# A third buffer for both split expert weights, laid over the sent rows, and an expert tile loop that ends with a tile of half width

## The chip, the cores and the metric

The kernel runs on one core of a Trainium2 chip. Its engines are TensorE (PE: matmuls, and its weight loads as PEld), VectorE (DVE), ScalarE (ACT), GpSimd (POOL) and SyncE (SP, which issues most of the DMAs). The metric is the device time of one execution in microseconds (us), as the median of several runs; less is better.

## The reference: what is computed

Four layers run one after the other over x, 128 batches of 64 nodes with 128 features (8192 tokens). Each adds its result of the layer-normed x to x.

```
x = x + L0_gnn(layernorm(x), adj, ...)     # two graph products, then LSTMs over windows of 1 to 4 nodes
x = x + L0_ffn(layernorm(x), ...)          # one of 32 small experts for each token
x = x + L1_gnn(layernorm(x), adj, ...)     # eigenvectors of a graph Laplacian, products with U and its transpose
x = x + L1_ffn(layernorm(x), ...)          # two of 8 experts for each token, 128 -> 512 -> 128
```

The change touches the last layer, L1_ffn:

```
gate_logits = xf @ Wg + bg
top_w, top_i = jax.lax.top_k(gate_logits, 2); top_w = softmax(top_w)
for e in range(8):
    h = gelu(xf @ W1[e] + b1[e])                       # 128 x 512 weights
    out = out + w_dense[:, e:e + 1] * (h @ W2[e] + b2[e])   # 512 x 128 weights
```

## The kernel before, in words

**Routing.** While the third layer still runs, the normed rows of its tokens are put together in an SBUF tensor XROW (16 tiles of 4 blocks of 132 floats a partition). GpSimd sends each row twice (128 indirect DMAs, line 558) into the DRAM array `slots`, which holds the rows of each expert side by side. When the last has landed, XROW is no longer needed; at the very end of the kernel its first 32 KB a partition serve as YIN, the input buffers of the last stage.

**The expert loop.** The 16384 rows (8192 tokens, two choices) are cut into TILES1 = 39 tiles: FULLS = 32 of 512 rows and HALVES = 7 of half width, 256 rows, so that no expert needs more than what is left over rounded up to a half tile. The order is fixed when the program is built: RUN = 4 full tiles and then one half tile, so tiles 4, 9, 14, 19, 24, 29 and 34 are half, and the loop ends with the full tiles 35 to 38. Which expert and which rows a tile is for is worked out on the chip and stands in a table TAB. The table has 40 places, one for each full and half tile of 8 runs; the last place is not used.

**The weights.** Each weight of an expert is split into a high and a low part (`wsplit` in DRAM). For each tile SyncE loads W1T (512 KB) and W2T (512 KB), each into one of two buffers (`k % 2`), the biases BT (4 KB, four buffers) and the rows XR (264 KB, three buffers; half of it for a half tile). Tile k's weights are always loaded anew. One pass of the loop on SyncE is: wait until the first products (`hid`) of tile k-2 are done, load W1T for tile k; load BT for k; wait and load XR for k+2; wait until the second products (`used`) of tile k-2 are done, load W2T for tile k.

**TensorE in a tile.** For each of the C1 = 4 columns c of the hidden layer come three matmuls with W1T (lines 1892 to 1894: high by high, low by high, high by low), and three pieces later three with W2T. After the first column XR of the next tile is turned (line 1827, into XH by ScalarE and XL by VectorE, line 1374), and once a tile the result of an earlier one is turned back. ScalarE does the gelu of each piece twice (HIDH and NX, lines 1590 and 1591) and VectorE takes the difference HIDL (line 1418).

**Giving back.** VectorE weights the turned result of a tile (line 1398 into BACK, a part of NXT with two buffers) and GpSimd scatters it to `shares_out` with one indirect DMA for each 128 rows (line 565): 4 for a full tile, 2 for a half one, 142 in all. When those of the last two tiles have landed, SyncE loads both shares of all tokens into YIN, VectorE adds them to X, and SyncE stores the output (lines 449 to 459).

```
for k in range(TILES1):
    if k >= 2:
        sp.wait_ge(S["f1", "hid"], C1 * (k - 1))
        load_weights(k, 0)
    ...
    if k >= 2:
        sp.wait_ge(S["f1", "used"], C1 * (k - 1))
    if k >= 1:
        load_weights(k, 1)
```

Of the kernel before, what the change touches and what calls it, by code (L numbers as in the profile page):

```python
# [13 lines left out]
F32 = mybir.dt.float32  # L14
BF16 = mybir.dt.bfloat16
F32R = mybir.dt.float32r
# [73 lines left out]
def build(nc, xT, xrows, adj, adjT, wg, bg0, bg1, wihT, whhT, bih, bhh, rwT, rb, f0w1, f0b1, f0w2, f0b2,  # L90
          g1w, g1b1, g1b2, wgate, bgate, f1w1, f1w2, f1b, out):
    with ExitStack() as ctx:
# [16 lines left out]
        NXT = sb("NXT", [P, GROUP, TILE])  # L109
        XROW = sb("XROW", [P, NT, 4, ROW_F])  # L110
        YIN = XROW[:, :, :, :].rearrange("p t q c -> p (t q c)")[:, 0:4 * 4 * TILE]\
# [98 lines left out]
        ADJT = sb("ADJT", [NODES, NODES])  # L210
        mix_zero = sem("mix_zero")
        WLOADS = [
# [63 lines left out]
        for st, names in (("g0", "sum sq sd rec wgm wgc y1 y1s m1 g y2 y2s m2 out"),  # L276
                          ("f0", "res " + LN + "kept lg lgs small oh ohT nots flags hid act o fin relu room bank out"),
                          ("g1", "mean cent sq var sd rec y1 y1s m1 g y2 y2s m2"),
                          ("f1", "xo mean sd rec rows nxt nxts lg lgs small oh rank ranked slots sent split kept0 kept1 side prefill table "
                                  "xr0 xr1 xr2 w10 w11 w20 w21 bt0 bt1 bt2 bt3 xT xh xl gs tanh idx hid act low used yf back "  # L280
                                  "out added0 added1 yin0 yin1 yin2 yin3 pair fin stored")):
            for n in names.split():
                S[st, n] = sem(f"{st}_{n}")
        L = {(p, n): sem(f"lstm{p}_{n}") for p in range(1, SKIPS + 1) for n in ("gate", "act", "fc", "c", "tc", "h")}
        stored = sem("stored")
        block = ctx.enter_context(nc.Block())
# [35 lines left out]
        def natural(t, n=1):  # L322
            return (NX, CX)[t // 4 % 2][:, t % 4:t % 4 + n, :]

        def parts(k):
            return (HALF_TILE if k % (RUN + 1) == RUN else TILE) // P

# [22 lines left out]
        def _(sp):  # L350
# [13 lines left out]
            for dst, src in GLOADS:  # L364
                sp.dma_start(dst, src).then_inc(ld_g, 16)
            sp.wait_ge(mix_zero, 1)
            for r in range(2):
# [17 lines left out]
            for e in range(E1):  # L385
                sp.wait_ge(S["f1", "split"], 4 * (e + 1))
                sp.dma_start(wsplit[0, e], W1T[:, e % 2, :, :].bitcast(F32)).then_inc(S["f1", f"kept{e % 2}"], 16)
                sp.dma_start(wsplit[1, e], W2T[:, e % 2, :, :].bitcast(F32)).then_inc(S["f1", f"kept{e % 2}"], 16)
            sp.dma_start(bsplit.rearrange("e p k -> p e k"), B1[:, :, :]).then_inc(S["f1", "side"], 16)

# [5 lines left out]
            sp.wait_ge(S["f1", "table"], 1)  # L396
            for r in range(2):
                sp.wait_ge(S["f1", f"kept{r}"], 32 * E1 // 2)
            sp.wait_ge(S["f1", "side"], 16)
            def load_weights(k, w):  # L400
                e = sp.value_load(TAB[0:1, 1, k:k + 1], min_val=0, max_val=E1 - 1)
                sp.dma_start((W1T, W2T)[w][:, k % 2, :, :].bitcast(F32),
                             wsplit[w, bass.ds(e, 1), :, :, :].rearrange("e p a h -> (e p) a h"))\
                  .then_inc(S["f1", f"w{w + 1}{k % 2}"], 16)

            def load_side(k):
                e = sp.value_load(TAB[0:1, 1, k:k + 1], min_val=0, max_val=E1 - 1)
                sp.dma_start(BT[:, k % 4, :], bsplit[bass.ds(e, 1), :, :].rearrange("e p k -> (e p) k"))\
                  .then_inc(S["f1", f"bt{k % 4}"], 16)
# [6 lines left out]
            def load_rows(k):  # L416
                if k >= 3:
                    sp.wait_ge(S["f1", "xT"], k - 2)
                    sp.wait_ge(S["f1", "idx"], k - 2)
                first = sp.value_load(TAB[0:1, 0, k:k + 1], min_val=0, max_val=SLOT_ROWS - TILE)  # L420
                sp.dma_start(XR[:, k % 3, 0:parts(k), :],
                             slots[bass.ds(first, parts(k) * P), :].rearrange("(p q) c -> p q c", q=parts(k)))\
                  .then_inc(S["f1", f"xr{k % 3}"], 16)

            load_rows(0)
            load_rows(1)
            for k in range(TILES1):
                if k >= 2:
                    sp.wait_ge(S["f1", "hid"], C1 * (k - 1))
                    load_weights(k, 0)  # L430
                if k >= 4:
                    sp.wait_ge(S["f1", "yf"], k - 3)
                    sp.wait_ge(S["f1", "idx"], k - 3)
                if k >= 1:
                    load_side(k)
                if k + 2 < TILES1:
                    load_rows(k + 2)
                if k >= 2:
                    sp.wait_ge(S["f1", "used"], C1 * (k - 1))
                if k >= 1:  # L440
                    load_weights(k, 1)

# [24 lines left out]
        def _(pool):  # L467
# [11 lines left out]
            g.drain().then_inc(consts, 1)  # L479
            g.nop().then_inc(mix_zero, 1)  # L480
            g.memset(before_b[:, :], 1.0)
# [4 lines left out]
            g.memset(PAD[:, :, TOKEN:TOKEN + 1], NO_TOKEN)  # L486
            for numbers, step, first, apart in ((tile_in_turn, 1, 0, [[1, HALVES + 1]]),
                                                (tile_whole, 1, FULLS, [[1, (HALVES + 1) // 2], [0, 2]]),
                                                (tile_row, TILE, FULLS * TILE, [[HALF_TILE, HALVES + 1]])):
                g.iota(numbers[:, :, 0:RUN], [[step * RUN, HALVES + 1], [step, RUN]], base=0, channel_multiplier=0,  # L490
                       allow_small_or_imprecise_dtypes=True)
                g.iota(numbers[:, :, RUN], apart, base=first, channel_multiplier=0, allow_small_or_imprecise_dtypes=True)
# [1107 lines left out]
        def _(pe):  # L1600
# [306 lines left out]
            for j in range(C1 * TILES1 + 6):  # L1907
                k, c = j // C1, j % C1
                if k < TILES1:
                    if c == 0:  # L1910
                        pe.wait_ge(S["f1", "xl"], k + 1)
                        pe.wait_ge(S["f1", f"w1{k % 2}"], 16 * (k // 2 + 1))
                    if j >= 3:
                        pe.wait_ge(S["f1", "act"], j - 2)
                    cols = slice(c * P, (c + 1) * P)
                    w = wide_of(k)
                    product(PS[:, 1 + j % 3, w], W1T[:, k % 2, 0, cols], W1T[:, k % 2, 1, cols], XH[:, k % 2, w], XL[:, k % 2, w],
                            True, True).then_inc(S["f1", "hid"], 1)
                    if c == 0 and k + 1 < TILES1:
                        turn_tile(k + 1)  # L1920
                i = j - LAG
                if 0 <= i < C1 * TILES1:
                    k, c = i // C1, i % C1
                    cols = slice(c * P, (c + 1) * P)
                    if c == 0:
                        pe.wait_ge(S["f1", f"w2{k % 2}"], 16 * (k // 2 + 1))
                        if k >= 2:
                            pe.wait_ge(S["f1", "yf"], k - 1)
                    pe.wait_ge(S["f1", "low"], i + 1)
                    w = wide_of(k)  # L1930
                    product(PS[:, 4 + k % 2, w], W2T[:, k % 2, 0, cols], W2T[:, k % 2, 1, cols],
                            HIDH[:, i % RING, w], HIDL[:, i % RING, w], c == 0, c == C1 - 1).then_inc(S["f1", "used"], 1)
# [41 lines left out]
```

## Time and profile before

| | |
|---|---|
| time of the runs, median | 1574.49 us (3 runs, 1574.31 to 1575.48) |
| time of the profiled execution | 1573.91 us |
| its span, first to last instruction | 1572.1 us |
| PE busy | 1266.0 us (81%) |
| DVE busy | 1195.6 us (76%) |
| ACT busy | 663.2 us (42%) |
| POOL busy | 361.7 us (23%) |
| expert loop, first product to last scatter issued | 1279.65 to 1534.49 us |
| last stage (loads of the shares, sums, stores) | 1534.49 to 1572.1 us |

The busy shares are averages over stages with different limits. The change touches the span only from about 1274 us on, so the profile is read there by stretches and by single instructions. A matmul's recorded end is modelled and lies over the start of the next, so the time that TensorE gives away is read from the distance of two starts: 512 columns follow each other every 0.23 us and 256 columns every 0.12 us when nothing waits.

### The profile page before, as it was taken

The numbers are of one execution on the slowest core, as the hardware profiler recorded it, in microseconds if no ns is written. First come the engines' busy times: TensorE is split into PE (matmuls) and PEld (weight loads), VectorE is DVE, ScalarE is ACT, GpSimd is POOL, SyncE is SP. The second block draws the span as 40 slices with busy tenths as digits, with TensorE's granted clock in tenths as the row PEclk, the third lists the DMA queues.
The fourth block names the chain that finished last, engine by engine and source line by source line (L and its number), as shares of the span: only waits on it lengthen the run. The fifth ranks groups of instructions, "written<-read, shape, count | busy, mean of one in ns | idle before, by whom it ended". The sixth has DMA issues, their size and how long they took to land.

```text
span 1572.1 us, 20858 instructions
## 1 busy us (share of the span) xinstructions
PE 1266.0 (81%) x4794; PEld 788.3 (50%) x4794; DVE 1195.6 (76%) x6237; ACT 663.2 (42%) x1364; POOL 361.7 (23%) x392
## 2 busy tenths in 40 slices
PE   4767766898877888797999999998888249999970
PEld 3656653343444333476333333337777237778850
DVE  7888887988888789644999997873666627777764
ACT  2333323744454443321333333323444138888850
POOL 1000000000000003313600000010677725665560
PEclk8555556999999888888999999998889669999995
DMA  9339920000000000000400000000111147877749
GB/s 352 100 117 352 354 73 0 0 0 1 1 0 0 1 1 0 1 0 27 189 1 0 0 0 0 1 0 3 44 54 54 54 143 242 257 251 245 258 153 324
DMA packets 82056, 143.65 MB, mean 91 GB/s; under 512 B 17184, under 2 KB 58176, under 8 KB 80928
## 3 DMA queue, kind: packets, MB, share of 16 engines
q1 hardware_dynamic: 73312, 124.59, 23.9%
q0 software_dynamic: 8640, 17.97, 3.2%
q8 instruction: 29, 0.48, 0.1%
q14 instruction: 75, 0.61, 0.1%
HBM read 75.39 MB, written 67.07 MB: 91 GB/s over the span
## 4 chain that ended last, share of the span: by engine, by line
PE 60%; DVE 24%; POOL 5%; ACT 4%; issue 4%; DMA 2%; SPq 1%; ACTq 0%; POOLq 0%; DVEq 0%
PE PS L1799 8%; PE PS L1789 7%; PE PS L1736 6%; PE PS L1729 6%; PE PS L1892 4%; POOL slots L558 4%; PE PS L1893 4%; PE PS L1894 4%; PE PS L1791 3%; PE PS L1827 2%; PE PS L1672 2%; PE PS L1837 2%; PE PS L1768 1%; ACT SQ L1495 1%; PE PS L1613 1%
## 5 line engine op out<-in xcount | busy, mean ns | idle before, releaser
L1729 PE MATMUL PS<-Hh,WL 128*128 x504 | 213.6, 574 | 40.2 <-ACT CX L1495 20.5
L1729 PEld LDWEIGHTS PS<-Hh,WL 128*128 128x128 f32 x504 | 100.3, 202 | 147.7 <-issue 134.2
L520 POOL TENSOR_TENSOR X<-X,Hh 128x512 f32<-128x512 f32 x16 | 26.1, 1668 | 631.5 <-DVE Hh L1026 631.5
L565 POOL DMA_INDIRECT shares_out<-NXT,SEND x142 | 142.7, 1005 | 119.5 <-DVE NXT L1398 75.8
L1532 ACT ACTIVATE CX<-PS,B 128x512 f32<-128x512 f32 x128 | 87.3, 686 | 189.0 <-PE PS L1791 188.9
L1736 PE MATMUL PS<-NX,WL 128*128 128x512 f32 (+1 forms) x288 | 123.5, 575 | 29.1 <-DVE NX L1026 29.1
L558 POOL DMA_INDIRECT slots<-XROW,SLOT x128 | 123.4, 964 | 87.2 <-DVE SLOT L1275 46.5
L1799 PE MATMUL PS<-CX,W 128*128 128x512 f32 x256 | 141.9, 641 | 0.0
L1418 DVE TENSOR_TENSOR HIDL<-NX,HIDH 128x512 fp32r<-128x512 f32 (+1 forms) x156 | 98.9, 639 | 50.3 <-ACT NX L1591 50.1
L1789 PE MATMUL PS<-Hh,W 128*128 (+1 forms) x256 | 133.2, 602 | 1.2 <-ACT WL L1513 0.9
L1590 ACT ACTIVATE HIDH<-PS,BT 128x512 fp32r<-128x512 f32 (+1 forms) x156 | 101.6, 651 | 37.8 <-PE PS L1894 30.4
L1495 ACT ACTIVATE CX<-PS,BLS 128x512 f32<-128x512 f32 (+1 forms) x126 | 76.4, 635 | 96.1 <-PE PS L1736 62.5
L1495 ACT ACTIVATE SQ<-PS,BLS 128x512 f32<-128x512 f32 (+1 forms) x126 | 76.7, 639 | 69.4 <-PE PS L1736 60.2
L1736 PEld LDWEIGHTS PS<-NX,WL 128*128 128x128 f32 x288 | 57.7, 205 | 90.9 <-issue 41.5
L1591 ACT ACTIVATE NX<-PS,BT 128x512 f32<-128x512 f32 (+1 forms) x156 | 100.7, 645 | 0.0
L1672 PE MATMUL PS<-QB,YQ 64*128 64x64 f32 (+42 forms) x128 | 38.8, 391 | 70.2 <-DVE QB L847 68.2
L1444 ACT ACTIVATE sc<-sc,eps_c 128x1 f32<-128x1 f32 (+1 forms) x63 | 18.6, 294 | 172.8 <-DVE sc L819 169.9
L541 POOL TENSOR_TENSOR X<-X,SQ 128x512 f32 x16 | 20.3, 1271 | 266.1 <-ACT SQ L1538 266.1
L1789 PEld LDWEIGHTS PS<-Hh,W 128*128 128x128 f32 x256 | 46.7, 190 | 63.8 <-issue 63.3
L1672 PEld LDWEIGHTS PS<-QB,YQ 64*128 64x128 f32 x128 | 30.3, 293 | 86.2 <-DVE QB L847 83.2
L1892 PE MATMUL PS<-XH,W1T 128*128 128x512 f32 (+1 forms) x156 | 63.6, 408 | 8.4 <-issue 6.4
L1634 PE MATMUL PS<-MIX_A,SQ 128*128 128x128 f32 x256 | 63.7, 429 | 8.2 <-DVE SQ L607 7.6
(495 smaller groups left out, 2996.0 us busy)
## 6 DMA issues: line engine op xcount, KB each, us to landing
slots<-LG SPq DMA_DIRECT2D x30, 1188.0 KB, 15.5
W1T<-wsplit SPq DMA_DIRECT2D x39, 512.0 KB
W2T<-wsplit SPq DMA_DIRECT2D x39, 512.0 KB, 4.2
XR<-slots SPq DMA_DIRECT2D x32, 264.0 KB
XROW<-shares_out SPq DMA_DIRECT2D x16, 512.0 KB, 7.9
X<-xT SPq DMA_DIRECT2D x4, 1024.0 KB, 9.6
W<-f1w SPq DMA_DIRECT2D x2, 2048.0 KB, 12.3
wsplit<-W1T SPq DMA_DIRECT2D x8, 512.0 KB, 2.7
```

The lines of the kernel that those rows point to most:

```text
L558: g.indirect_dma_start(slots, bass.IndirectOffsetOnAxis(ap=SLOT[:, h, j:j + 1], axis=0), XROW[:, h * G1 + u, q, :], None).then_inc(S["f1", ...
L565: g.indirect_dma_start(shares_out, bass.IndirectOffsetOnAxis(ap=SEND[:, k % SENDS, q:q + 1], axis=0), BACK[:, k % 2, q * P:(q + 1) * P], N ...
L1418: v.tensor_tensor(HIDL[:, j % RING, w], NX[:, j % RING, w], HIDH[:, j % RING, w].bitcast(F32), ALU.subtract)\
L1495: last = a(GT[u][:, k, 0:cols], PS[:, 4 * u + k, 0:cols], ACT.Tanh if k == 2 else ACT.Sigmoid, bias=BLS[:, p - 1, k:k + 1])
L1590: a(HIDH[:, j % RING, w], PS[:, 1 + j % 3, w], ACT.Gelu, bias=BT[:, k % 4, c:c + 1])
L1591: a(NX[:, j % RING, w], PS[:, 1 + j % 3, w], ACT.Gelu, bias=BT[:, k % 4, c:c + 1]).then_inc(S["f1", "act"], 1)
L1672: mm(PS[:, 0, i:NODES], YQ[:, 0:1].broadcast_to([NODES, P]), QB[0:NODES, i:], start=True, stop=True)\
L1729: ins = mm(wide(PS[:, 4 * u + k, :], p), WIH[:, p - 1, k, :], window(p, i, u, t), start=True, stop=(t == 0))
L1736: mm(wide(PS[:, 4 * u + k, :], p), WHH[:, p - 1, k, :], wide(HS[:, u, :], p), start=False, stop=True).then_inc(L[p, "gate"], 1)
L1789: mm(PS[:, k % 4, :], W10[:, c, :], Hh[:, tok(g * GROUP + u)], start=True, stop=False)
L1799: mm(PS[:, 4 + u, :], W20[:, c, :], CX[:, j % 4, :], start=(c == 0), stop=False)\
L1892: mm(out, wh, xh, start=start, stop=False)
```

## The change

Three things are changed. First, XROW's space gets a second use: an 8 KB a partition tensor RS3 is laid over its start, as third buffer of W1T (its first half) and of W2T (its second half). The buffers are now taken in turn by `k % 3`, and SyncE's loop loads the weights of tile k when the products of tile k-3 are done. XR keeps its three buffers and is now loaded for k+1 in the pass of k. Second, the order of tiles: the half place of the first run is left out instead of the one of the last (`place(k)`), so that the loop begins with 8 full tiles, the half tiles are 8, 13, 18, 23, 28, 33 and 38, and the last tile is half. The numbers of the table that GpSimd writes at the start are turned round to fit. Third, some semaphores and one no-op of GpSimd are saved, which the new ones need.

```diff
-        XROW = sb("XROW", [P, NT, 4, ROW_F])
+        with ExitStack() as rows_sent:
+            XROW = rows_sent.enter_context(nc.sbuf_tensor("XROW", [P, NT, 4, ROW_F], F32))
+        RS3 = sb("RS3", [P, 4, TILE], F32R)
+        REST = sb("REST", [P, NT * 4 * ROW_F - 4 * TILE])
...
+        def split_weights(w, k):
+            spare = RS3[:, 2 * w:2 * w + 2, :]
+            return (W1T, W2T)[w][:, k % 3, :, :] if k % 3 < 2 else spare
+
+        def place(k):
+            return k if k < RUN else k + 1
+
         def parts(k):
-            return (HALF_TILE if k % (RUN + 1) == RUN else TILE) // P
+            return (HALF_TILE if place(k) % (RUN + 1) == RUN else TILE) // P
...
-            sp.wait_ge(mix_zero, 1)
+            sp.wait_ge(consts, 1)
...
             load_rows(0)
             load_rows(1)
-            for k in range(TILES1):
-                if k >= 2:
-                    sp.wait_ge(S["f1", "hid"], C1 * (k - 1))
-                    load_weights(k, 0)
+            load_side(1)
+            load_weights(1, 1)
+            load_rows(2)
+            for k in range(2, TILES1):
+                if k >= 3:
+                    sp.wait_ge(S["f1", "hid"], C1 * (k - 2))
+                load_weights(k, 0)
                 if k >= 4:
                     sp.wait_ge(S["f1", "yf"], k - 3)
                     sp.wait_ge(S["f1", "idx"], k - 3)
-                if k >= 1:
-                    load_side(k)
-                if k + 2 < TILES1:
-                    load_rows(k + 2)
-                if k >= 2:
-                    sp.wait_ge(S["f1", "used"], C1 * (k - 1))
-                if k >= 1:
-                    load_weights(k, 1)
+                load_side(k)
+                if k + 1 < TILES1:
+                    load_rows(k + 1)
+                if k >= 3:
+                    sp.wait_ge(S["f1", "used"], C1 * (k - 2))
+                load_weights(k, 1)
...
-            for numbers, step, first, apart in ((tile_in_turn, 1, 0, [[1, HALVES + 1]]),
-                                                (tile_whole, 1, FULLS, [[1, (HALVES + 1) // 2], [0, 2]]),
-                                                (tile_row, TILE, FULLS * TILE, [[HALF_TILE, HALVES + 1]])):
+            for numbers, step, first, apart in ((tile_in_turn, 1, HALVES, [[-1, HALVES + 1]]),
+                                                (tile_whole, 1, FULLS + HALVES // 2, [[-1, (HALVES + 1) // 2], [0, 2]]),
+                                                (tile_row, TILE, FULLS * TILE + HALVES * HALF_TILE, [[-HALF_TILE, HALVES + 1]])):
...
-                        pe.wait_ge(S["f1", f"w1{k % 2}"], 16 * (k // 2 + 1))
+                        pe.wait_ge(S["f1", f"w1{k % 3}"], 16 * (k // 3 + 1))
```

How the order moves is seen at two places. On SyncE, early in the expert loop, before: the load of XR for tile 4 (a half tile), then W2T for tile 2, then W1T for tile 3. TENSOR_LOAD reads the tile's entry of the table and carries the wait.

```order
L420 TENSOR_LOAD TAB [waits f1_idx,f1_xT]
L420 ISA x2
L421 ISA
L421 DMA XR<-slots 128x264
L401 TENSOR_LOAD TAB [waits f1_used]
L401 ISA x2
L402 ISA
L402 DMA W2T<-wsplit 128x1024
L401 TENSOR_LOAD TAB [waits f1_hid]
L401 ISA x2
L402 ISA
L402 DMA W1T<-wsplit 128x1024
```

The same place now: the load of XR for tile 4 (now full), then W2T for tile 3, then W1T for tile 4.

```order
L427 TENSOR_LOAD TAB [waits f1_idx,f1_xT]
L427 ISA x2
L428 ISA
L428 DMA XR<-slots 128x528
L408 TENSOR_LOAD TAB [waits f1_used]
L408 ISA x2
L409 ISA
L409 DMA W2T<-wsplit 128x1024
L408 TENSOR_LOAD TAB [waits f1_hid]
L408 ISA x2
L409 ISA
L409 DMA W1T<-wsplit 128x1024
```

The succession and its waits are the same; both weights behind the same XR are those of one tile later.

On TensorE, the end of the loop before: the last W1T products of tile 38, its first W2T products, and the turns back (NXT) of tiles 37 and 38.

```order
L1892 MATMUL PS<-XH,W1T 128x512
L1893 MATMUL PS<-XH,W1T 128x512
L1894 MATMUL PS<-XL,W1T 128x512
L1892 MATMUL PS<-HIDH,W2T 128x512
L1893 MATMUL PS<-HIDH,W2T 128x512
L1894 MATMUL PS<-HIDL,W2T 128x512
...
L1827 MATMUL PS<-ident,NXT 128x128 x4
...
L1827 MATMUL PS<-ident,NXT 128x128 x4
```

The same place now; RS3 is the third buffer.

```order
L1899 MATMUL PS<-XH,RS3 128x256
L1900 MATMUL PS<-XH,RS3 128x256
L1901 MATMUL PS<-XL,RS3 128x256
L1899 MATMUL PS<-HIDH,RS3 128x256
L1900 MATMUL PS<-HIDH,RS3 128x256
L1901 MATMUL PS<-HIDL,RS3 128x256
...
L1834 MATMUL PS<-ident,NXT 128x128 x4
...
L1834 MATMUL PS<-ident,NXT 128x128 x2
```

The matmuls of the last tile have 256 columns instead of 512, its turn back has two pieces instead of four, and GpSimd issues two scatters for it instead of four; the tile of number 4 has grown from half to full in turn. The numbers of instructions of the loop are the same in sum.

## Rows read from the trace of the kernel before

**Rows 1.** The page: span, and the chain that ended last by engine.

```profile
span 1572.1 us, 20858 instructions
...
PE 60%; DVE 24%; POOL 5%; ACT 4%; issue 4%; DMA 2%; SPq 1%; ACTq 0%; POOLq 0%; DVEq 0%
```

**Rows 2.** Busy time by stretch: us, PE, PEld, DVE, ACT, POOL, clock, DMA, GB/s.

```profile
1310.62:1341.98 31.36, 29.95 (x156) 24.28 (x157) 24.11 (x61) 25.96 (x50) 18.02 (x19) 1.00 0.80 247
...
1464.16:1493.82 29.66, 29.64 (x157) 24.43 (x157) 23.24 (x59) 25.45 (x49) 15.75 (x16) 1.00 0.77 251
...
1513.31:1534.49 21.18, 9.61 (x46) 7.06 (x44) 8.95 (x20) 5.92 (x11) 15.33 (x16) 0.78 0.22 71
1534.49:1572.10 37.61, 0.00 (x0) 0.00 (x0) 19.61 (x16) 0.00 (x0) 0.00 (x1) 0.50 0.96 337
```

**Rows 3.** TensorE's waits, 1272 to 1515 us: total, times, longest.

```profile
PE PS L1892 <- issue: 6.4, 9, 1.1
PE PS L1892 <- DVE XL L1374: 2.0, 2, 1.4
PE PS L1892 <- DMA W2T<-wsplit: 0.2, 1, 0.2
```

**Rows 4.** Timeline of TensorE in the expert loop: start, duration, instruction, idle before.

```profile
1304.78 0.28 PE L1892 MATMUL PS<-XH,W1T 128*128 128x256 f32 x1
...
1310.62 0.47 PE L1892 MATMUL PS<-XH,W1T 128*128 128x512 f32 x1 [0.79 <-issue]
...
1341.98 0.47 PE L1892 MATMUL PS<-XH,W1T 128*128 128x512 f32 x1 [1.05 <-issue]
...
1347.53 0.50 PE L1892 MATMUL PS<-XH,W1T 128*128 128x512 f32 x1
...
1353.87 0.40 PE L1892 MATMUL PS<-XH,W1T 128*128 128x512 f32 x1
...
1360.35 0.40 PE L1892 MATMUL PS<-XH,W1T 128*128 128x512 f32 x1
...
1366.60 0.28 PE L1892 MATMUL PS<-XH,W1T 128*128 128x256 f32 x1
...
1488.90 0.28 PE L1892 MATMUL PS<-XH,W1T 128*128 128x256 f32 x1
...
1493.54 0.28 PE L1894 MATMUL PS<-HIDL,W2T 128*128 128x256 f32 x1
1493.82 0.47 PE L1892 MATMUL PS<-XH,W1T 128*128 128x512 f32 x1
...
1498.93 0.50 PE L1892 MATMUL PS<-HIDH,W2T 128*128 128x512 f32 x1 [0.15 <-DMA W2T<-wsplit]
...
1506.83 0.40 PE L1892 MATMUL PS<-XH,W1T 128*128 128x512 f32 x1
```

**Rows 5.** Timeline of SyncE's queue: issues of weight loads.

```profile
1305.42 0.34 SPq L402 DMA_DIRECT2D W1T<-wsplit  x1
...
1493.86 0.34 SPq L402 DMA_DIRECT2D W2T<-wsplit  x1
```

**Rows 6.** Timeline of VectorE: the XL of tile 11, and the last weighting.

```profile
1346.79 0.68 DVE L1374 TENSOR_TENSOR XL<-PS,XH 128x512 fp32r<-128x512 f32 x1
...
1525.79 0.69 DVE L1398 TENSOR_TENSOR NXT<-PS,WSIDE 128x512 f32<-128x512 f32 x1 [2.65 <-DMA shares_out<-NXT,SEND]
```

**Rows 7.** Timeline of GpSimd: scatters of the result.

```profile
1492.89 0.96 POOL L565 DMA_INDIRECT shares_out<-NXT,SEND  x1 [2.46 <-issue]
...
1498.07 1.47 POOL L565 DMA_INDIRECT shares_out<-NXT,SEND  x1 [0.30 <-issue]
...
1514.16 0.95 POOL L565 DMA_INDIRECT shares_out<-NXT,SEND  x1 [3.61 <-DVE NXT L1398]
...
1519.66 0.96 POOL L565 DMA_INDIRECT shares_out<-NXT,SEND  x1 [0.73 <-DVE NXT L1398]
...
1533.54 0.95 POOL L565 DMA_INDIRECT shares_out<-NXT,SEND  x1 [0.30 <-issue]
```

More of the change, by code:

```diff
@@ L210, in build @@
         ADJT = sb("ADJT", [NODES, NODES])
-        mix_zero = sem("mix_zero")
         WLOADS = [
@@ L278, in build @@
                           ("g1", "mean cent sq var sd rec y1 y1s m1 g y2 y2s m2"),
-                          ("f1", "xo mean sd rec rows nxt nxts lg lgs small oh rank ranked slots sent split kept0 kept1 side prefill table "
-                                  "xr0 xr1 xr2 w10 w11 w20 w21 bt0 bt1 bt2 bt3 xT xh xl gs tanh idx hid act low used yf back "
+                          ("f1", "xo mean sd rec rows nxt nxts lg lgs small oh rank ranked slots sent split kept0 kept1 prefill table "
+                                  "xr0 xr1 xr2 w10 w11 w12 w20 w21 w22 bt0 bt1 bt2 bt3 xT xh xl gs tanh idx hid act low used yf back "
                                   "out added0 added1 yin0 yin1 yin2 yin3 pair fin stored")):
@@ L283, in build @@
                 S[st, n] = sem(f"{st}_{n}")
-        L = {(p, n): sem(f"lstm{p}_{n}") for p in range(1, SKIPS + 1) for n in ("gate", "act", "fc", "c", "tc", "h")}
-        stored = sem("stored")
+        L = {(p, n): sem(f"lstm{p}_{n}") for p in range(1, SKIPS + 1) for n in ("gate", "act", "fc", "c", "tc", "h") if p > 1 or n != "fc"}
         block = ctx.enter_context(nc.Block())
@@ L388, in _ @@
                 sp.dma_start(wsplit[1, e], W2T[:, e % 2, :, :].bitcast(F32)).then_inc(S["f1", f"kept{e % 2}"], 16)
-            sp.dma_start(bsplit.rearrange("e p k -> p e k"), B1[:, :, :]).then_inc(S["f1", "side"], 16)
+            sp.dma_start(bsplit.rearrange("e p k -> p e k"), B1[:, :, :]).then_inc(S["f1", "kept0"], 16)
             sp.wait_ge(mixes_ready, 1)
@@ L396, in _ @@
             sp.wait_ge(S["f1", "table"], 1)
-            for r in range(2):
-                sp.wait_ge(S["f1", f"kept{r}"], 32 * E1 // 2)
-            sp.wait_ge(S["f1", "side"], 16)
+            sp.wait_ge(S["f1", "kept0"], 32 * E1 // 2 + 16)
+            sp.wait_ge(S["f1", "kept1"], 32 * E1 // 2)
             def load_weights(k, w):
-                e = sp.value_load(TAB[0:1, 1, k:k + 1], min_val=0, max_val=E1 - 1)
-                sp.dma_start((W1T, W2T)[w][:, k % 2, :, :].bitcast(F32),
+                e = sp.value_load(TAB[0:1, 1, place(k):place(k) + 1], min_val=0, max_val=E1 - 1)
+                sp.dma_start(split_weights(w, k).bitcast(F32),
                              wsplit[w, bass.ds(e, 1), :, :, :].rearrange("e p a h -> (e p) a h"))\
-                  .then_inc(S["f1", f"w{w + 1}{k % 2}"], 16)
+                  .then_inc(S["f1", f"w{w + 1}{k % 3}"], 16)
             def load_side(k):
-                e = sp.value_load(TAB[0:1, 1, k:k + 1], min_val=0, max_val=E1 - 1)
+                e = sp.value_load(TAB[0:1, 1, place(k):place(k) + 1], min_val=0, max_val=E1 - 1)
                 sp.dma_start(BT[:, k % 4, :], bsplit[bass.ds(e, 1), :, :].rearrange("e p k -> (e p) k"))\
@@ L419, in load_rows @@
                     sp.wait_ge(S["f1", "idx"], k - 2)
-                first = sp.value_load(TAB[0:1, 0, k:k + 1], min_val=0, max_val=SLOT_ROWS - TILE)
+                first = sp.value_load(TAB[0:1, 0, place(k):place(k) + 1], min_val=0, max_val=SLOT_ROWS - TILE)
                 sp.dma_start(XR[:, k % 3, 0:parts(k), :],
@@ L479, in _ @@
             g.drain().then_inc(consts, 1)
-            g.nop().then_inc(mix_zero, 1)
             g.memset(before_b[:, :], 1.0)
@@ L1916, in _ @@
                     w = wide_of(k)
-                    product(PS[:, 1 + j % 3, w], W1T[:, k % 2, 0, cols], W1T[:, k % 2, 1, cols], XH[:, k % 2, w], XL[:, k % 2, w],
+                    product(PS[:, 1 + j % 3, w], split_weights(0, k)[:, 0, cols], split_weights(0, k)[:, 1, cols], XH[:, k % 2, w], XL[:, k % 2, w],
                             True, True).then_inc(S["f1", "hid"], 1)
@@ L1925, in _ @@
                     if c == 0:
-                        pe.wait_ge(S["f1", f"w2{k % 2}"], 16 * (k // 2 + 1))
+                        pe.wait_ge(S["f1", f"w2{k % 3}"], 16 * (k // 3 + 1))
                         if k >= 2:
@@ L1930, in _ @@
                     w = wide_of(k)
-                    product(PS[:, 4 + k % 2, w], W2T[:, k % 2, 0, cols], W2T[:, k % 2, 1, cols],
+                    product(PS[:, 4 + k % 2, w], split_weights(1, k)[:, 0, cols], split_weights(1, k)[:, 1, cols],
                             HIDH[:, i % RING, w], HIDL[:, i % RING, w], c == 0, c == C1 - 1).then_inc(S["f1", "used"], 1)
```

## The prediction

> **What bounds the kernel now.** I began with the page's chain [rows 1]: TensorE has 60% of it, but over all stages, and the change touches one stage only. So I cut the expert loop into stretches at the first product of every fifth tile, the one behind a half tile [rows 2]. The reader is to see two things there. In 1310.62 to 1341.98 (tiles 5 to 9) PE is busy for 29.95 of 31.36 us with its clock at 1.00, ACT for 25.96, DVE for 24.11 and POOL for 18.02: TensorE sets the pace. And the same work takes 31.36 us in one stretch and 29.66 in another, so some time is given away, a different amount each time. In 1513.31 to 1534.49, from the first product of the last tile to the last scatter, PE is busy for 9.61 of 21.18 us and POOL for 15.33: there GpSimd's scatters are the path. In the last 37.61 us neither works, and the DMA share is 0.96.
>
> The list of TensorE's waits [rows 3] says what it waits for: 6.4 us in 9 waits before the first W1T product of a tile, put down to "issue", that is to nothing the profile can name; 2.0 us for XL, both near the loop's start; 0.2 us for a W2T load. The timeline [rows 4] places them: 0.79 and 1.05 us idle before tiles 5 and 10, both right behind a half tile.
>
> I take the unnamed releaser to be the W1T load. SyncE issues that of tile 5 at 1305.42 [rows 5], and the product starts at 1310.62 [rows 4]: 5.20 us. The one wait that the profile does name a load for is W2T of tile 35, issued at 1493.86 [rows 5] and used at 1498.93 [rows 4]: 5.07 us, nearly the same, so the two waits look alike. The load of W1T for tile k can be issued only when the products with W1T of tile k-2 are done, about when tile k-1 starts. A full tile lasts some 6.4 us and hides 5.2; a half tile doesn't.
>
> **The third buffer.** In SyncE's program the loads keep their places and their waits and each weight is that of one tile later. So XR, BT and POOL's scatters meet the same queue as before, and W1T and W2T have the time of one more tile: 5.2 us of load against at least 4.8 + 5.6 us of two tiles. All waits on weights should go. What they cost, from the starts of first products [rows 4]:
> - Tiles 10 to 13 took 5.55, 6.34, 6.48 and 6.25 us (1341.98, 1347.53, 1353.87, 1360.35, 1366.60) with no idle time before a first product. Tile 34, a half one, took 1493.82 - 1488.90 = 4.92; its last product started 0.28 before the next tile's where 0.12 is usual, so 4.76 without a wait. A run of five without waits: 24.62 + 4.76 = 29.38 us.
> - From tile 5 to tile 35 are six runs: 1493.82 - 1310.62 = 183.20, less 6 x 29.38 = 176.28: 6.92 us.
> - Tile 4: 1310.62 - 1304.78 = 5.84, less 4.76: 1.08 us.
> - Tiles 35 and 36: 1506.83 - 1493.82 = 13.01, less 5.55 + 6.34: 1.12 us.
>
> Together 9.12 us. This is more than the 6.6 us of rows 3 because recorded ends lie over the wait's beginning. The true value lies between those two if my clean run is a lucky one, so the removed waits are worth 6.6 to 9.1 us; I take 9.12, since the run of 29.66 us was in fact seen whole.
>
> The loads at the loop's start change too: W2T for tile 1 and W1T for tile 2 go out some microseconds earlier, behind the XR of tiles 0 and 1. The XR of tile 0, for which all wait, is still issued first. I cost this at nothing; were the cover not there, XR of tile 1 could be late by the 1.2 us by which two issues move at most. The table's numbers, the saved no-op and the merged semaphores lie long before, off the path: nothing.
>
> **The half tile at the end.** Tile 37 is now preceded by 31 full and 6 half tiles instead of 30 and 7. A full tile between full ones takes (6.34 + 6.48) / 2 = 6.41 us; a half one adds 29.38 - 4 x 6.41 = 3.74. So tile 37 starts 2.67 us later for this and 9.12 us earlier for the waits: at 1500.38 instead of 1506.83.
>
> From there the scatters decide [rows 7]. Those of tile 35 began at 1514.16, 7.33 us behind the start of tile 37; now at 1507.71. From 1519.66 to 1533.54 POOL issued 12 scatters, 11 steps of 1.262 us, without a wait. The scatters of tiles 35 to 38 were 16 with one wait of 0.73 us (0.43 over the usual 0.30 between two) and will be 14. Is POOL kept busy? Tile 36's began 5.50 us behind tile 35's; the first two columns of tile 38 are half now, 6 matmuls shorter by 0.11 us each, so its result comes 4.8 us behind, and 4 scatters last 5.05. Yes, just. The last weighting waited 2.65 us for a buffer that a scatter frees [rows 6] and still had its result 3 us before POOL came to it; that order stays. The last scatter then ends at 1507.71 + 13 x 1.262 + 0.95 = 1525.07 instead of 1534.49: 9.42 us earlier. If POOL does wait between tiles 35 and 36 as before, 9.0. The landing and the last stage keep their 37.61 us.
>
> **Sum.** Between 9.0 and 9.4 I take 9.2 us. The profiled execution took 1573.91 us, span and 1.8 us around it; the new one should take 1564.7. It lies 0.58 below the median of the runs shown, so the median to expect is 1574.49 - 9.2 = 1565.3 us. Of it about 7.6 is the third buffer's and 1.6 the end's (worked out under the second rival), and the second only because POOL, not PE, ends the loop.
>
> **Rivals.**
> - XL takes the place of the load. Behind a half tile XL is tight: that of tile 11 ended at 1346.79 + 0.68 = 1347.47 [rows 6] and the product started at 1347.53 [rows 4]. It comes 5.5 us after the start of tile 10, a price already in my 5.55. But in front of tile 10 ACT and DVE had 1.05 us of idle time to catch up, and without it they may start behind. Against it: tile 35 had almost no wait before it and the run of 29.66 was seen, and ACT is busy for 25.96 of 31.36. If it holds, 0.5 to 1 us comes back behind each of six half tiles: 3 to 6 us, and 1568.3 to 1571.3.
> - The waits are not loads. "Issue" names nobody; a sequencer that is slow at the change of tile would look the same. Then only the end gains: six half tiles have a follower instead of seven (a seventh of 9.12, 1.3 us), tile 37 comes 2.67 - 1.3 = 1.4 later, 2 scatters and the 0.43 less take off 3.0: 1.6 us, 1572.9. That is no change that can be told. The row of W2T with its 5.07 us speaks against.
> - By the rule of the Trainium skill (DMA: Bandwidth & Descriptors, "Anatomy of one DMA"), a load takes about 2.0 us and its bytes at 436 GB/s, so an estimate of 3.2 us for 512 KB; the load of tile 5 would be there before the half tile ends, and this rival's 1572.9 would be the result. The trace disagrees: the named load took 5.07 us, with the DMA share at 0.77 to 0.80.
> - Slower: POOL becomes the bound of the whole loop. The loads now press on the same transfers more densely, and single scatters were stretched already: one has 2.46 us of idle time before it, one lasted 1.47 us instead of 0.96 [rows 7]. POOL has 18 scatters a run; it would set the pace above 29.38 / 18 = 1.63 us each and eat up the gain above about 1.71, against 1.262. At 1.77 in all (1.47 + 0.30) a run would last 31.9, 2.5 us more than clean, six times: 15 us, 1580. Only some scatters in the trace are so long, and the bytes stay the same.
> - The Trainium skill (same page, "Issuing engines are not separate DMA queues") has it that DMAs of all engines run on the same 16 and interleave; this allows for the slower case but gives no size for it.
>
> **How the numbers follow.** My forecast has 0.80, with its own range 1563.5 to 1568; XL 0.12; the waits no loads 0.05; slower 0.03. The range takes in the forecast and most of the XL case: 1563.2 to 1570.0. From no change this kernel can be told by about 0.2%, 3.1 us: faster 0.92, same 0.05, slower 0.03.
>
> **What would show it.** Right: no idle time before a first product of W1T behind a half tile (8, 13, ... 33), runs of 29.4 us, tile 37 at about 1500.4, 14 scatters in a row from 1507.7 at 1.26 us. Wrong: waits of L1899 on XL, or still on "issue", in that place; XR named as a releaser; gaps between scatters over 1.3 us in the last four tiles; or a pause of POOL before tile 36 or 37, which would show that TensorE or the landing of a scatter, not POOL, ends the loop.

## The result and the profile after

The changed kernel takes 1562.62 us (median of 4 executions, 1560.03 to 1563.06), the kernel before beside it 1574.4 (4 executions, 1574.06 to 1575.48): ratio of the two times 0.9922, 95% interval 0.9911 to 0.9934. It was timed twice more, against kernels of before on the same chip: 1564.98 us, ratio 0.9936 (0.9922 to 0.995), and 1565.43 us, ratio 0.9932 (0.9915 to 0.9948). So it is faster, by 10 to 12 us, and the first median lies 0.6 us under the range that I gave.

The stretches of the changed kernel, with the columns of rows 2, are a run of five tiles (9 to 13), the last such run (29 to 33), the end from 1504.04 us on, 0.18 us behind the first product of tile 38 (1503.86), and the last stage:

```profile
span 1560.5 us, 20856 instructions
...
1332.85:1362.14 29.29, 29.29 (x158) 24.37 (x157) 23.88 (x61) 25.96 (x51) 17.82 (x19) 1.00 0.84 264
1450.04:1479.32 29.28, 29.28 (x159) 24.39 (x157) 23.83 (x61) 25.98 (x51) 17.66 (x19) 1.00 0.84 260
1504.04:1522.07 18.03, 6.59 (x43) 5.25 (x42) 6.55 (x19) 3.93 (x11) 13.66 (x14) 0.83 0.14 49
1522.07:1560.50 38.43, 0.00 (x0) 0.00 (x0) 19.60 (x16) 0.00 (x0) 0.00 (x1) 0.50 0.94 329
```

TensorE is busy for all of a run, and every run takes the same 29.3 us where rows 2 had 31.36 and 29.66. The same bytes in less time take the DMA share from 0.80 to 0.84. TensorE's waits between 1270 and 1510 us, the whole list:

```profile
PE PS L1834 <- DMA XR<-slots: 37.0, 1, 37.0
PE PS L1899 <- DVE XL L1381: 2.0, 2, 1.4
PE PS L1834 <- DVE NXT L1414: 0.4, 1, 0.4
```

The first is the wait for the loop's beginning. The 6.4 us on "issue" and the 0.2 us on W2T [rows 3] are gone, the two waits on XL at the start have stayed. The last is a turn back near the loop's end. The timeline of TensorE at the first half tile (tile 8, starting at 1328.11) and behind it; the trace prints RS3 as RS:

```profile
1328.11 0.27 PE L1899 MATMUL PS<-XH,RS 128*128 128x256 f32 x1
...
1332.85 0.40 PE L1899 MATMUL PS<-XH,W1T 128*128 128x512 f32 x1
...
1338.39 0.50 PE L1899 MATMUL PS<-XH,W1T 128*128 128x512 f32 x1
...
1344.74 0.39 PE L1899 MATMUL PS<-XH,RS 128*128 128x512 f32 x1
...
1497.62 0.40 PE L1899 MATMUL PS<-XH,W1T 128*128 128x512 f32 x1
```

The half tile takes 4.74 us, the next 5.54 and 6.35, the numbers of the clean run put together from rows 4 (4.76, 5.55, 6.34). Tile 37 starts at 1497.62.

GpSimd at the end: 14 scatters from tile 35 on, where rows 7 had 16.

```profile
1504.44 0.96 POOL L572 DMA_INDIRECT shares_out<-NXT,SEND  x1 [1.06 <-DVE NXT L1405]
...
1507.02 1.16 POOL L572 DMA_INDIRECT shares_out<-NXT,SEND  x1 [0.30 <-issue]
1508.48 0.96 POOL L572 DMA_INDIRECT shares_out<-NXT,SEND  x1 [0.30 <-DVE NXT L1405]
...
1521.11 0.96 POOL L572 DMA_INDIRECT shares_out<-NXT,SEND  x1 [0.30 <-issue]
```

No wait is left between tiles 35 and 36: the scatters follow each other without one until the last, so GpSimd ends the loop. (The row at 1508.48 names VectorE, but has the usual 0.30 us before it.)

**Where the 11.6 us between the two spans lie.** The loop's first W1T product was at 1279.65 us before and is at 1277.25 now. Counted from it:

| | before | after | difference |
|---|---|---|---|
| first product of the loop | 1279.65 | 1277.25 | -2.40 |
| from there to the start of tile 37 | 227.18 | 220.37 | -6.81 |
| to the first scatter of tile 35 | 234.51 | 227.19 | -7.32 |
| to the end of the last scatter | 254.84 | 244.82 | -10.02 |
| the last stage | 37.61 | 38.43 | +0.82 |
| from the first product to the end of the span | 292.45 | 283.25 | -9.20 |

So the loop and what follows give 9.20 us, and 2.40 us come from stages whose work the change leaves as it is. The last stage does the same work too; over the 14 profiled executions of this study it took 37.1 to 38.7 us, in no order that follows the edits, so its +0.82 us is chance as well. The first and last LSTM products in both, before first (count, shortest/median/longest in ns, first and last start):

```profile
L1729 PE MATMUL PS<-Hh,WL x504: 445/592/1217, 257.4 to 642.2; 128*128 x168
```

```profile
L1736 PE MATMUL PS<-Hh,WL x504: 446/592/1216, 258.0 to 635.9; 128*128 x168
```

The LSTM stage took 384.8 us before and 377.9 after, 6.9 us less; in its stretch from 550 to 600 us the granted clock was 0.84 before and 0.93 after:

```profile
550.00:600.00 50.00, 41.36 (x79) 0.84 0.00 0
```

```profile
550.00:600.00 50.00, 39.65 (x85) 0.93 0.00 0
```

The router stage behind it gave 3.2 us of it back (114.4 and 117.6 us from the last LSTM product to the first expert product of the second layer).

The 14 profiled executions fall into groups by the clock of this stretch, though the longest stage is not the one with the lowest clock: six with 0.84 took 384.5 to 384.9 us, seven with 0.93 took 377.7 to 382.7, one with 0.90 took 389.4. The kernel itself doesn't decide it. The changed kernel had 0.93 here and 0.84 in its two repetitions (384.9 and 384.7 us); the kernel before had 0.84 here and 0.90 in its repetition; with the small edits alone it was 0.93.

### The profile page after: what moved, and what is told of

Same layout as the page of the kernel before. It is cut to its first block, busy times and chain, and to the rows that moved or that the text cites. A ratio compares the mean times of both kernels' runs of the same rounds, so it can differ in the third digit from the quotient of the medians.

```text
span 1560.5 us, 20856 instructions
## 1 busy us (share of the span) xinstructions
PE 1258.7 (81%) x4794; PEld 787.1 (50%) x4794; DVE 1194.7 (77%) x6237; ACT 664.0 (43%) x1364; POOL 361.1 (23%) x392
## 4 chain that ended last, share of the span: by engine, by line
PE 60%; DVE 24%; POOL 5%; ACT 5%; issue 4%; DMA 2%; SPq 1%; ACTq 0%; POOLq 0%; DVEq 0%
PE PS L1806 9%; PE PS L1796 7%; PE PS L1743 6%; PE PS L1736 5%; PE PS L1899 4%; PE PS L1901 4%; PE PS L1900 4%; POOL slots L565 4%; PE PS L1798 3%; PE PS L1834 2%; PE PS L1679 2%; PE PS L1844 2%; PE PS L1775 2%; ACT SQ L1502 1%; PE PS L1752 1%
## 5 line engine op out<-in xcount | busy, mean ns | idle before, releaser
L1743 PE MATMUL PS<-NX,WL 128*128 128x512 f32 (+1 forms) x288 | 116.6, 549 | 30.4 <-DVE NX L1033 30.4
L1641 PEld LDWEIGHTS PS<-MIX_A,SQ 128*128 128x128 f32 x256 | 56.0, 322 | 11.2 <-DVE SQ L614 8.7
```

The costliest lines, as they stand in the source:

```text
L1641: last = mm(PS[:, bank, q * P:(q + 1) * P], src[:, t % 4, q * P:(q + 1) * P], weight, start=True, stop=True)
L1743: mm(wide(PS[:, 4 * u + k, :], p), WHH[:, p - 1, k, :], wide(HS[:, u, :], p), start=False, stop=True).then_inc(L[p, "gate"], 1)
```

## The experiments

Twelve kernels ran. All are edits or repetitions of the changed kernel, but for one repetition of the kernel before. The diffs are cut to their main lines. A ratio is the time over that of the kernel before, timed on the same chip; its 95% interval follows. "Loop" is the start of tile 37, counted from the first W1T product; "scatters" the end of the last scatter, and "to end" the end of the span, counted from there too. The kernels before and after have 227.2, 254.8, 292.5 and 220.4, 244.8, 283.3.

**The small edits alone** (1: two buffers, the old loop on SyncE, the old order; what is left is the layout, the semaphores, the no-op).

```diff
-            return (W1T, W2T)[w][:, k % 3, :, :] if k % 3 < 2 else spare
+            return (W1T, W2T)[w][:, k % 2, :, :]
...
-            return k if k < RUN else k + 1
+            return k
...
```

> The kernel before with only what is left of the change when the third buffer is not used and the order of tiles is the old one: the space of the sent rows laid out anew, the merged and saved semaphores and the saved no-op. Theory A, the 2.4 us that the changed kernel was early at the first product of the expert loop are chance (the granted clock in the LSTM stage differs from one execution to another): the time is that of before within 0.1%, 1573 to 1576 us, and the first product starts anywhere between 1276 and 1281 us. Theory B, they come from these small edits: 1572 us or less, and the first product at about 1277 us. The expert loop is as before in both: 254.8 us from its first product to the end of the last scatter.

Measured: ratio 1.0004 (0.999 to 1.0018), 1576.06 us; first product at 1281.05; loop 227.5, scatters 255.2, to end 293.5. The small edits are worth nothing that this can show, and theory B falls for them. What I hadn't reckoned with is the spread: 22 executions of the kernel before, on the same chip, took 1571.33 to 1581.82 us. The 1573 to 1576 us that I had expected was too narrow a range.

**The third buffers alone** (2: the order of tiles undone).

```diff
-            return k if k < RUN else k + 1
+            return k
...
```

> The changed kernel with the old order of tiles (4 full, 1 half, the last four full): the third buffers alone. Theory A, the waits behind half tiles are the weight loads: no wait before a first product of W1T behind tiles 4, 9, ... 34, runs of five tiles of 29.3 us, tile 37 starts 218.1 us behind the first product instead of 227.2, and the time is 1566.3 to 1567 us (before less 7.6 to 9). The rival, the waits are something else that the other order of tiles removed: the runs stay at 30 to 31 us and the time is 1573 to 1575 us.

Measured: 1565.76 us, ratio 0.9951 (0.9927 to 0.9975); loop 220.1, scatters 247.8, to end 284.9. Every run of five takes 29.3 to 29.4 us and no wait on "issue" or a load is left before a product: theory A holds, the waits were the weight loads. But tile 37 starts at 220.1 and not at 218.1. One wait makes up the missing 2 us, here as the scatter of GpSimd, the weighting on VectorE and the turn back on TensorE show it:

```profile
1482.21 0.95 POOL L572 DMA_INDIRECT shares_out<-NXT,SEND  x1 [2.69 <-issue]
...
1484.73 0.96 POOL L572 DMA_INDIRECT shares_out<-NXT,SEND  x1 [0.30 <-issue]
```

```profile
1490.89 0.69 DVE L1405 TENSOR_TENSOR NXT<-PS,WSIDE 128x512 f32<-128x512 f32 x1 [2.50 <-DMA shares_out<-NXT,SEND]
```

```profile
1492.63 0.44 PE L1834 MATMUL PS<-ident,NXT 128*128 128x128 f32 x2 [2.29 <-DVE NXT L1414]
```

GpSimd pauses 2.69 us in the middle of tile 31, before its second scatter. Its last scatter goes out at 1484.73 and only at 1490.89 does its landing release VectorE, which needs the buffer BACK for tile 33 and has waited 2.50 us; TensorE waits 2.29 us for VectorE. The kernel before has the pause too [rows 7, 2.46 us at 1492.89]; there VectorE waited 1.12 us, and TensorE has no wait on VectorE in that place, but one of 0.50 us on "issue" at 1500.39.

**The new order alone** (3: two buffers and the old loop on SyncE).

```diff
-            return (W1T, W2T)[w][:, k % 3, :, :] if k % 3 < 2 else spare
+            return (W1T, W2T)[w][:, k % 2, :, :]
...
```

> The changed kernel with two buffers for the weights and the old loop on the load queue: the new order of tiles alone. Theory A: the waits of 0.5 to 1.1 us behind half tiles stay, at tiles 9, 14, ... 34 now, and the end is shorter by two scatters: 1.6 us less than before, 1572.8 us. The rival, the order of tiles is what matters (the last half tile takes more from the end than I worked out): 1570 us or less.

Measured: 1571.51 us, ratio 0.9976 (0.9961 to 0.9992); loop 228.9, scatters 253.3, to end 290.6: 1.8 us less than the kernel before, where 1.6 was worked out. The last scatter ends 1.5 us earlier than there; the other 0.3 us is the last stage. The waits on "issue" are there, 5.3 us in 9:

```profile
PE PS L1898 <- issue: 5.3, 9, 1.0
```

The median says 3.8 us less, but its profiled execution had the first product at 1274.56, the earliest of all. The pause of GpSimd ahead of the 114th of its 142 scatters, the second of tile 31 in the old order, is not there.

**A third buffer for W1T only** (4: W2T keeps two and is loaded a pass later).

```diff
-            return (W1T, W2T)[w][:, k % 3, :, :] if k % 3 < 2 else spare
+            if w:
+                return W2T[:, k % 2, :, :]
+            return W1T[:, k % 3, :, :] if k % 3 < 2 else spare
...
+                if k >= 3:
+                    sp.wait_ge(S["f1", "used"], C1 * (k - 2))
+                    load_weights(k - 1, 1)
```

> The changed kernel with a third buffer for W1T only; W2T has two, and is loaded one pass later. Theory A, what counts is the time between the earliest issue of a load and the product that needs it, against 5.1 us of load: the waits on W1T are gone, but behind a half tile W2T is issued about when the next tile starts and needed some 4.1 us later, so a wait of 0.6 to 1 us behind each of the six half tiles appears at the first W2T product: 1566 to 1569 us. The rival, W2T had slack enough (it waited 0.2 us once in the kernel before): the same time as the changed kernel, 1562 to 1564 us.

Measured: 1565.41 us, ratio 0.9932 (0.991 to 0.9955); loop 222.9, scatters 247.4, to end 286.1, 2.8 us more than with both. The tile behind a half one takes 5.74 to 6.28 us instead of 5.53, and the waits are named now:

```profile
PE PS L1902 <- DMA W2T<-wsplit: 1.1, 3, 0.6
```

The mechanism is right, the size was too large: 0.2 to 0.75 us a half tile and not 0.6 to 1, and the median lies under the 1566 to 1569 us expected. The medians can't tell this kernel from the changed one (1564.98 and 1565.43 us in its repetitions, see below); the loop can, with 222.9 against 220.4 us.

**The kernel before and the changed kernel once more** (5 and 6, and 11 later; unchanged).

> The kernel before once more, word for word. Theory A, the stages ahead of the expert loop differ from one execution to another: its ratio to the kernel before is 1.000 within 0.15%, single executions spread over 5 us or more (1571 to 1580 us), and the profiled one has its first expert product anywhere from 1274 to 1282 us and 292.5 +- 1 us from there to the end of the span. Theory B, the kernel before has a place of its own for that product: it is at 1279.7 +- 0.5 us again.

> The changed kernel once more, word for word. Theory A, the change is worth what the loop shows, 9.2 us, and the rest of the first result was chance: ratio to before 0.9942 (0.9935 to 0.9948), 283.3 +- 1 us from the first expert product to the end of the span, and that product anywhere from 1274 to 1282 us. Theory B, the change also takes 2.4 us from the stages ahead: ratio 0.9922 to 0.993 again, the product at 1277.3 +- 0.5 us.

> The changed kernel a third time, beside the next one on the same chip. From its first expert product to the end of the span 282.5 to 283.3 us again, ratio to before 0.9935 to 0.9948.

| | before | before again | after | after again | third time |
|---|---|---|---|---|---|
| first product | 1279.65 | 1284.42 | 1277.25 | 1280.66 | 1280.50 |
| loop | 227.2 | 228.5 | 220.4 | 220.5 | 220.4 |
| scatters | 254.8 | 256.2 | 244.8 | 245.0 | 244.8 |
| to end | 292.5 | 293.8 | 283.3 | 282.5 | 283.4 |

The kernel before against itself: 1.0003 (0.9991 to 1.0015), 12 executions from 1573.42 to 1580.68 us. The first product of the same kernel moves by 4.8 us, that of the changed one by 3.4; theory A holds in this, theory B doesn't, though 1284.42 lies outside the 1274 to 1282 us that I had allowed, and 293.8 us to the end outside 292.5 +- 1. With two profiled executions of before and three of after, the change is worth 293.1 - 283.1 = 10.0 us from the first product on, more than the 9.2 of the first pair, whose kernel before had the shortest loop of the two. The last LSTM product starts at 647.0 us in the kernel before again and at 643.3 and 642.9 in the changed one, so the spread arises in stages that no edit touches.

**The pause of GpSimd** (7 and 8: the third buffers alone, with 8 and 40 no-ops; 9: with 8 sends issued twice). The first part of the diff is number 7's, the second number 9's.

```diff
...
+            for _ in range(8):
+                g.nop()
             pool.wait_ge(S["f1", "prefill"], 16 * PADS)
...
+                if h == 1:
+                    pool.wait_ge(S["f1", "sent"], 16 * LISTS)
+                    for j in range(8):
+                        g.indirect_dma_start(slots, bass.IndirectOffsetOnAxis(ap=SLOT[:, 0, j:j + 1], axis=0),
+                                             XROW[:, j // 4, j % 4, :], None).then_inc(S["f1", "sent"], 16)
```

> The third buffers with the old order of tiles, and 8 no-ops in GpSimd's program, where it waits for the first slots anyway. In the profiles of all three kernels with the old order GpSimd paused 2.5 to 3.0 us ahead of scatter 114 without a releaser, in none with the new order. Theory C, the pause belongs to a place in GpSimd's program (its instructions are fetched there): with 8 instructions more ahead of it it comes some scatters earlier, at 106 to 113. Theory D, it belongs to tile 31 (what the other engines and DMAs do then): it stays at scatter 114. Time 1566 us in both.

> The same with 40 no-ops. Theory C: the pause comes still earlier, at another scatter than with 8, and where it falls into a wait for a tile's result it costs nothing: then 2.3 us less than the third buffers alone, 282.6 us from the first expert product to the end of the span instead of 284.9. Theory D: at scatter 114 again, 284.9 us.

> The third buffers with the old order of tiles, and 8 of the 128 indirect DMAs that send the rows issued twice (the same rows to the same places), while GpSimd waits for slots. The pause ahead of scatter 114 didn't move with no-ops. Theory E, it belongs to the count of GpSimd's indirect DMAs (128 + 113 are issued before it): it comes at scatter 106 now. Theory D, it belongs to tile 31: it stays at scatter 114. In both, 284 to 286 us from the first expert product to the end of the span if it costs TensorE its 2.3 us, 282.5 if it falls into a wait.

Measured: 1566.13 us (0.9939, 0.9923 to 0.9955), 1567.12 (0.995, 0.993 to 0.9969), and 1578.6 (1.0017, 1.0005 to 1.003; its first product is some 10 us late for the sends added). The pause stays ahead of scatter 114 in all three:

```profile
1486.29 0.96 POOL L574 DMA_INDIRECT shares_out<-NXT,SEND  x1 [2.41 <-issue]
```

```profile
1485.45 0.95 POOL L574 DMA_INDIRECT shares_out<-NXT,SEND  x1 [3.00 <-issue]
```

```profile
1457.74 1.29 POOL L577 DMA_INDIRECT shares_out<-NXT,SEND  x1 [5.12 <-issue]
...
1496.98 0.96 POOL L577 DMA_INDIRECT shares_out<-NXT,SEND  x1 [2.42 <-issue]
```

Theories C and E fall for it, as far as they concern GpSimd's own program. In 7 and 8 TensorE's wait that follows is 2.17 and 1.45 us.

The 5.12 us ahead of scatter 91 are not a pause of that length. It is the first scatter of tile 25, behind a half tile, and in the other six profiles with the old order GpSimd waits 4.48 to 4.54 us for VectorE's result there. Here is the same place with 40 no-ops:

```profile
1446.20 0.96 POOL L574 DMA_INDIRECT shares_out<-NXT,SEND  x1 [4.48 <-DVE NXT L1407]
```

A scatter starts 0.76 us behind the end of its weighting as a rule. In number 9 the 91st starts 1.41 us behind it and the 99th 0.75; in the six others the 99th starts 1.21 us behind it and the 91st 0.76. So a small delay, 0.45 us at the 99th, may have moved to the 91st with the 8 sends, as 0.65 us; this is one execution. To the end: 286.3, 285.2 and 289.2 us. The last lies outside what either theory gave: in it TensorE waited 3.01 us in tile 36 and 1.08 us in an earlier one.

**Two half tiles at the end** (10 and 12: the order of places changed once more, the work the same).

```diff
-            return k if k < RUN else k + 1
+            order = [n for n in range(PLACES) if n not in (RUN, PLACES - RUN - 2, PLACES - 1)]
+            return (order + [PLACES - RUN - 2, PLACES - 1])[k]
```

> The changed kernel with its last two half tiles side by side at the end (half tiles 8, 13, 18, 23, 28, 37, 38; the places of the table are taken in another order, the work is the same). Theory A, the scatters end the loop: tile 37 starts 2.6 us later (223 us behind the first product instead of 220.4), 12 scatters follow from tile 35 on instead of 14, which takes off 2.5 us, and the last scatter ends 244.5 to 245 us behind the first product, as in the changed kernel (244.8 and 245.0); ratio 0.993 to 0.995. The rival, TensorE ends it, and each half tile at the end takes off its own share of 1.6 us: 243.2 us.

> The two half tiles at the end once more. If the 1.1 us that its last scatter ended earlier (243.76 us behind the first product instead of 244.8 and 245.0) are its own: 243.5 to 244.1 us again, 281.5 to 282.3 us from the first product to the end of the span, and a median about 1 us below that of the changed kernel, which single executions that spread over 5 us can hardly show. If they were chance: 244.5 to 245.

Measured: 1563.57 us (0.9933, 0.9912 to 0.9954) and 1563.23 us (0.9919, 0.9903 to 0.9936); loop 223.2 twice, scatters 243.76 and 243.73, to end 281.8 and 282.4. Tile 37 starts when I said, and GpSimd works without a wait for the last 16 scatters, so it ends the loop, as theory A has it; the last scatter ends 1.1 us earlier than in the changed kernel, in both profiles, between the 244.5 to 245 of theory A and the 243.2 of the rival. The 12 scatters from tile 35 on begin 228.9 us behind the first product, where the start of tile 37 (223.2) and the changed kernel's 6.8 us from there would make 230.0, and hold no stretched one, where one of the changed kernel's 14 lasts 1.16 us and the next starts 1.46 us behind it instead of 1.26. The first and the last of the 12, in number 10:

```profile
1507.53 0.96 POOL L573 DMA_INDIRECT shares_out<-NXT,SEND  x1 [0.30 <-issue]
...
1521.41 0.96 POOL L573 DMA_INDIRECT shares_out<-NXT,SEND  x1 [0.30 <-issue]
```

This is the fastest version of the study by its last scatter; by medians it can't be told from the changed kernel (1563.23 against 1565.43 on the same chip, with executions of the one kernel over 2 us apart).

## Why the prediction was right and where it was wrong

**The waits are weight loads: right.** With the third buffers alone they vanish, with the order alone they stay. A removed 9.12 us minus 2.67 us for the half tile put tile 37 at 220.73 us behind the first product (1500.38 - 1279.65); it is at 220.37. The clean run of 29.38 us was 29.28 in fact. The upper of the two bounds, 9.12, was the true one: the starts of products measure a wait better than the idle times. The trace of the kernel before confirms the reading of the unnamed releaser: the semaphore of tile 5's W1T load, issued at 1305.42, got the last of its 16 updates at 1310.53, and the product started at 1310.62; for tile 10 it was issued at 1336.56, the last update came at 1341.89, and the product started at 1341.98. So these loads took 5.11 and 5.33 us.

**The rule of the Trainium skill** (DMA: Bandwidth & Descriptors, "Anatomy of one DMA"), by my estimate 3.2 us for a load of 512 KB, would have made the buffer worth nothing. That fit is the page's for DMAs issued from GpSimd, one by itself; these loads are SyncE's, beside other transfers, and took the 5.11 and 5.33 us above.

**The half tile at the end: right in the mechanism, two terms off against each other.** The first scatter of tile 35 comes 6.82 us behind the start of tile 37 and not 7.33. I had overlooked that in tile 37 the rows of the next tile are turned, and that this is a half one now: TensorE's turn of them takes 0.13 us instead of 0.36 from start to start, and VectorE's XL just before the weighting has 256 columns and starts the weighting's chain 0.27 us sooner. The distance is 6.84 with the new order alone and 7.31 with the third buffers alone, so it goes with the order. The 14 scatters took 17.63 us and not 17.36, one being stretched. The last scatter ends at 244.82 instead of 245.42 us behind the first product. That the sum to the end of the span is 9.20, just the 9.2 of the prediction, is luck: the last scatter ends 10.02 us earlier and not 9.4, and the last stage took 0.82 us more, where I had it unchanged. To the end of the span the order by itself gives 1.8 us (I had 1.6) and the third buffers 7.6 (7.6), each with its own last stage in it; to the last scatter they give 1.5 and 7.1 by themselves and 10.0 together.

**A part that I didn't see.** "That order stays" left out that GpSimd's pause of 2.46 us [rows 7] reaches TensorE once the load waits no longer hide it (that they hid it is my reading; no run separates the two). I named the pause, but only for the slower rival. With the third buffers and the old order TensorE waits 2.29, 2.17 and 1.45 us for it (2, 7 and 8); the new order has no such pause in seven profiled executions (at most 0.79 us ahead of that scatter). So the order of tiles is worth more beside the third buffers than alone: 2.0 to 2.9 us (against 2, 7 and 8) instead of 1.5 to the last scatter. The sum came out near without this because TensorE has no wait on VectorE there before the change.

**The rivals.** XL did not take the load's place: the tile behind a half one takes 5.54 us. GpSimd did not become the bound of the loop.

**The step that failed** is the one from the profiled execution to the median and its range: "It lies 0.58 below the median of the runs shown, so the median to expect is 1574.49 - 9.2". It takes the stages ahead of the loop as fixed, because three executions lay within 1.2 us. They are not: the first product of the loop was at 1274.56 to 1284.42 us in the profiled executions without added sends, and the kernel before took 1571.33 to 1581.82 us in 22 executions. The stages ahead were 2.40 us shorter in the changed kernel's profiled execution, by 6.9 us less in the LSTM stage. The two later medians, 1564.98 and 1565.43, lie at the 1565.3 predicted, but their kernels of before were at 1575.0 and 1575.3. A smaller part is a term of the sum: against all profiled executions of before the loop gives 10.0 us and not 9.2, since the waits on loads differ from one execution to another (227.2, 228.5 us to tile 37) and vanish whole. What stays open is why the LSTM stage's clock differs; I did not try to fix it. The changed kernel's own repetitions had the stage at 384.9 and 384.7 us, as the kernel before its 384.8; that the change takes a part of a microsecond there is not excluded by these numbers.

## What to carry to other kernels

A wait for which the profile names nobody can be dated: take the issue of the load that the instruction needs, and see if the distance is that of a load whose wait is named (5.20 and 5.07 us here). A long idle time without a name need not be a pause: compare the same place in another profile, and take the distance from the instruction that it truly needs. A buffer is short where the shortest tile, not the mean one, is shorter than the load, and the repeated start-to-start time without a wait gives the price of removing it. Before giving a range, ask how much the untouched stages move between executions, the ones behind the change too; three times that agree don't show it.

## What the runs showed of the hardware that I had not expected

- GpSimd, issuing indirect DMAs of 128 rows every 1.26 us, paused 2.2 to 3.0 us ahead of its 114th scatter in all seven profiled executions with the old order of tiles, and in none of the seven with the new one (at most 0.79 us there). It moved neither with 8 and 40 no-ops in its program nor with 8 DMAs more; what it is stays open. One lead is untested: in all seven a DMA that the trace calls "instruction" starts within 0.5 us of the pause's end (at 1493.07 beside 1492.89 in the kernel before, at 1482.07 beside 1482.21 with the third buffers alone), and with the new order the nearest comes 4.8 to 5.6 us behind that scatter.
- A delay of 0.45 us ahead of scatter 99, in six profiles, was gone in the one with 8 DMAs added before it, and the 91st had one of 0.65 us there.
- A load of 512 KB from SyncE took 5.11 and 5.33 us from its issue to its last semaphore update in the loop before, with the DMA share at 0.92 and 0.87 meanwhile.
- The LSTM stage, the same instructions, took 377.7 to 389.4 us between its first and last input product; the granted clock from 550 to 600 us was 0.93 in the seven shortest, 0.84 in six of 384.5 to 384.9 us and 0.90 in the longest.
